# Reordered steps in the second attention: sums turned before the keys' product, turned back before the third maxima

### What is the reference?

```python
Q = (query @ Wq).reshape(b, q_len, G, Hpg, dh)       # 4 groups of 4 heads, dh = 32
K = (key @ Wk).reshape(b, kv_len, G, dh)
V = (value @ Wv).reshape(b, kv_len, G, dh)
Q = Q / math.sqrt(dh)
scores = jnp.einsum('bqghd,bkgd->bghqk', Q, K)
scores = scores + m * rel[None, None, None]          # ALiBi
scores = jnp.where(mask[:, None, None, None, :], scores, neg)
w = jax.nn.softmax(scores, axis=-1)
out = jnp.einsum('bghqk,bkgd->bqghd', w, V)
return out.reshape(b, q_len, G * Hpg * dh) @ Wo
```

### Which lines change?

In each step, the turning of the sums of sequence b-1 moves from after the second maxima to after the first, ahead of the keys' product and of the fourth scores. The turning back moves from after the fourth maxima to before the third, directly after the fourth scores. VectorE takes the quotients before the keys' low part and the columns' low part before the fourth maxima; ScalarE takes the columns before the values. RING follows.

```diff
@@ the ring's order
-    RING += [("m", n, i) for n in _later for i in range(2)] + [("o", n, 0) for n in _last]
-    RING += [("m", n, i) for n in _later for i in range(2, AHEAD - 1)] + [("c", n, 0) for n in _last]
-    RING += [("m", n, AHEAD - 1) for n in _later]
+    RING += [("m", n, 0) for n in _later] + [("o", n, 0) for n in _last]
+    RING += [("m", n, 1) for n in _later] + [("c", n, 0) for n in _last]
+    RING += [("m", n, i) for n in _later for i in range(2, AHEAD)]
@@ ScalarE
                     exponents(b, 3)
+                    if b:
+                        columns1(b - 1)
                     if b + 3 < B:
                         values1(b + 3)
-                    if b:
-                        columns1(b - 1)
@@ VectorE
                     if later:
                         largest(b + 2, 0)
+                    if b:
+                        quotient1(b - 1)
                     if b + 3 < B:
                         keys1(b + 3)
                     if later:
-                        largest(b + 2, 1)
-                    if b:
-                        quotient1(b - 1)
-                    if later:
-                        for i in range(2, AHEAD - 1):
+                        for i in range(1, 3):
                             largest(b + 2, i)
                     if b:
                         columns1(b - 1)
                     if later:
-                        largest(b + 2, AHEAD - 1)
+                        for i in range(3, AHEAD):
+                            largest(b + 2, i)
@@ TensorE
                     scores(b, 2)
                     if later:
                         largest(b + 2, 0)
+                    if b:
+                        turn_sums(b - 1)
                     if b + 3 < B:
                         keys1(b + 3)
-                    scores(b, 3)
                     if later:
                         largest(b + 2, 1)
+                    scores(b, 3)
                     if b:
-                        turn_sums(b - 1)
+                        turn_back(b - 1)
                     if later:
                         largest(b + 2, 2)
                     if b + 3 < B:
                         values1(b + 3)
                     if later:
                         largest(b + 2, 3)
-                    if b:
-                        turn_back(b - 1)
-                    if later:
                         largest(b + 2, 4)
```

### What does the profiler show before the change?

How to read it: one execution, slowest core, us unless ns; L and a number is a source line. 1 busy time by engine, 2 the same in 40 slices (tenths; PEclk the granted TensorE clock), 3 DMA queues, 4 the chain that set the end, 5 groups by cost and what they waited for, 6 DMA issues and landing times.

```text
span 1776.4 us, 34600 instructions
## 1 busy us (share of the span) xinstructions
PE 1654.0 (93%) x13867; PEld 1061.6 (60%) x13867; DVE 1069.8 (60%) x1902; ACT 715.9 (40%) x1126; POOL 314.9 (18%) x330
## 2 busy tenths in 40 slices
PE   1979999999799999999999987999988899999999
PEld 0446666666555577876455554555543565787764
DVE  4745555555466587774563644666653667777755
ACT  2331222222143277774222342555541433777631
POOL 0010111111050212112130111111100502212154
PEclk9999999999899999999999997999997999999999
DMA  5011111111122288975222034333201123888734
GB/s 211 1 34 35 35 35 35 35 35 34 42 90 101 97 285 319 318 247 155 77 84 76 18 90 120 90 91 88 75 15 62 67 102 125 313 318 303 251 109 144
DMA packets 86652, 211.48 MB, mean 119 GB/s; under 512 B 17913, under 2 KB 42041, under 8 KB 85497
## 3 DMA queue, kind: packets, MB, share of 16 engines
q1 hardware_dynamic: 62800, 159.73, 27.0%
q0 software_dynamic: 9280, 30.42, 5.5%
q10 hardware_dynamic: 14448, 19.55, 3.1%
HBM read 173.05 MB, written 31.99 MB: 115 GB/s over the span
## 4 chain that ended last, share of the span: by engine, by line
PE 86%; DVE 6%; ACT 3%; issue 2%; ACTq 1%; DMA 1%; SPq 0%; POOL 0%; DVEq 0%
PE psum L1960 55%; PE psum L2197 7%; PE psum L2242 6%; PE psum L2387 4%; PE psum L2083 3%; PE psum L2332 2%; PE psum L2068 2%; PE psum L2371 2%; DVE work L1868 2%; PE psum L2216 1%; PE psum L2094 1%; ACTq L921 1%; PE psum L1973 1%; DVE work L1700 1%; DMA work<-in_ctxT 1%
## 5 line engine op out<-in xcount | busy, mean ns | idle before, releaser
L1960 PE MATMUL psum<-big,work 128*128 128x256 f16 (+3 forms) x2880 | 259.6, 251 | 7.6 <-DVE big L1780 7.4
L1960 PEld LDWEIGHTS psum<-big,work 128*128 128x128 f16 (+1 forms) x2880 | 240.5, 106 | 33.8 <-issue 10.4
L1960 PE MATMUL psum<-nT_hi,work 128*128 128x400 f16 (+1 forms) x1088 | 212.4, 338 | 0.3 <-issue 0.3
L1960 PE MATMUL psum<-wproj,work 128*128 128x512 f16 (+3 forms) x1152 | 163.7, 302 | 5.6 <-DVE wproj L1855 5.6
L1960 PE MATMUL psum<-work,wproj 128*128 128x361 f16 x960 | 159.6, 322 | 6.8 <-issue 5.3
L1960 PEld LDWEIGHTS psum<-nT_hi,work 128*128 128x128 f16 (+1 forms) x1088 | 110.4, 102 | 78.0 <-issue 6.2
L2197 PE MATMUL psum<-work,big 128*128 128x512 f16 (+3 forms) x663 | 149.3, 384 | 5.2 <-DVE x L1747 4.5
L1868 DVE TENSOR_REDUCE work<-psum 100x2 f32<-100x722 f32 x128 | 112.8, 903 | 46.9 <-PE psum L2332 45.7
L1960 PEld LDWEIGHTS psum<-wproj,work 128*128 128x128 f16 (+1 forms) x1152 | 96.7, 110 | 66.9 <-DVE wproj L1855 6.0
L1960 PEld LDWEIGHTS psum<-work,wproj 128*128 128x128 f16 x960 | 93.3, 99 | 65.6 <-issue 7.2
L2242 PE MATMUL psum<-work,big 128*128 128x512 f16 (+1 forms) x576 | 130.9, 379 | 0.0
(11 more groups left out here) (222 smaller groups left out, 2590.7 us busy)
## 6 DMA issues: line engine op xcount, KB each, us to landing
wproj<-in_w_expert SPq DMA_DIRECT2D x40, 704.0 KB, 6.0
work<-in_w_expert SPq DMA_DIRECT2D x40, 704.0 KB, 5.7
work<-in_ctxT SPq DMA_DIRECT2D x32, 722.0 KB, 4.5
wproj<-in_w_expert SPq DMA_DIRECT2D x20, 768.0 KB, 5.6
work<-in_w_expert SPq DMA_DIRECT2D x20, 768.0 KB, 7.0
ys_d<-big ACTq DMA_DIRECT2D x24, 512.0 KB, 6.8
xn_d<-norm SPq DMA_DIRECT2D x26, 256.0 KB, 2.0
big<-in_w_attn SPq DMA_DIRECT2D x6, 1024.0 KB, 13.0
```

The costliest lines, as they stand in the source:

```text
L1960: ins = nc.tensor.matmul(dst, stationary(sh, k), moving(mh, k), start=n == 0, stop=n == total - 1)
```

### What were the times without the change?

| | before |
|---|---|
| time, median of 3 runs | 1769.01 us (1768.25 to 1778.95) |
| time of the profiled execution | 1778.28 us |
| its span | 1776.4 us |
| TensorE busy | 1654.0 us (93%) |
| VectorE busy | 1069.8 us (60%) |
| ScalarE busy | 715.9 us (40%) |
| second attention's loop | about 1117 to 1355 us of the span |
| TensorE busy from 1180 to 1240 us | 56.9 of 60 us |
| granted TensorE clock from 1120 to 1300 us | 1.00 |
| granted TensorE clock from 1340 to 1360 us | 0.62 |

### What was predicted before the run?

The prediction took TensorE to set the time in the second attention's loop. Middle steps +2 us, last two steps -3 us and the clock's 1 us gain sum to -2 us: 1767 us, range 1760 to 1776.

### What happened to the run time?

About level: a run takes 0.26% less time than it did.

The change takes 1767.31 us (median of 20 runs, 1765.19 to 1771.49) against 1770.43 us for the kernel before (20 runs, 1767.67 to 1778.95): 3.1 us less by the medians. The ratio is 0.9974, with a 95% interval from 0.9963 to 0.9986. The ratio lies further down than the medians because 7 of the 20 runs of before are long executions, above 1774 us, and none of the change's; the first trace of before is such an execution (span 1776.4 us). The other 13 runs of before have a median of 1769.26 us, 1.95 us above the change's. The time is within 1%, lower, and clear of the noise.

What follows compares the result with a forecast made beforehand.

Steps and rivals of the forecast that it cites:

- TensorE's waits in the last two steps: Last two steps: the sums' turning fills the 1.35 us wait, quotients run under the 1.18 us one; about -1.4 us a step.
- the term for the clock: Last two steps: with fewer waits TensorE's halved clock may stay up, worth 0 to 6 us, taken as 1 us.
- the fifth maxima's wait: Middle steps: this wait for VectorE's reduction goes, as the turning back comes two units earlier; -0.66 us a step.
- the third's grows by 0.5: Middle steps: the third maxima's wait grows 0.5 us, as the turning back (0.51 us) replaces the sums' turning (1.04) as filler.
- a new one of 0.3 us: Middle steps: the next step's first maxima also wait for the fourth's reduction, about +0.3 us.
- The chain behind the wait: Middle steps, after the keys' product: high part 0.47 us, low part 0.54, reduction 0.90; keeps its length, about 2.1 us.
- 12 us as the most there was to win: Middle steps: only waits can move, at most 0.92 us in each of some 13 steps, 12 us in all.
- The strongest way to the other side: Middle steps: ScalarE's or VectorE's later order adds 0.4 us wait to each of 13 steps, giving 1774 us; no separate chance.

### Why was the prediction right?

The forecast was 1767 us, from 2 us less than before; 1767.31 us was measured, 3.1 us less by the medians (1770.43 us before in the same comparison) and 1.95 us less than the median of the 13 of before's 20 runs that lie below 1774 us. The mechanism, TensorE's waits in the last two steps, was right. That the number came out so close is in part luck: the term for the clock wasn't there, and errors within the last two steps cancelled.

**The main cause is the last two steps.** They have neither keys' and values' products nor, from the last transposition of the maxima on, any maxima, so TensorE waits there for exponents (1.35 us) and for quotients (1.18 us). With the sums turned ahead of the fourth scores, that turning (1.04 us) runs under the exponents, and the quotients under the fourth scores. With the new order in these two steps alone the kernel took 1766.77 us against 1770.08, and the traces show 3.09 us less from the last transposition of the maxima to the output product (22.53 against 25.62 us). The prediction said 1.4 us a step, 3 us in all. The sum is right and the split was not: step 14, the last but one, gives 1.07 us, because the next step's scores then wait 0.80 us for the fourth exponents, a wait that the prediction didn't have, and step 15 gives 2.02 us, because nothing follows it that needs them at once. Nor does the turning fill the whole first wait: 0.48 us of it is left.

**The middle steps give nothing, and why.** The prediction said that the fifth maxima's wait of 0.66 us goes, that the third's grows by 0.5 and that a new one of 0.3 us appears in the next step: 0.15 us longer, 2 us in all. Measured: the 0.66 goes, the third's grows from 0.26 to 0.79 us, the new one is 0.19 us, and a step takes 15.66 us in place of 15.57, 1.15 us in all over twelve steps. That is read from the traces; with the new order in the middle steps alone the median was 0.7 us below before (1768.99 against 1769.72 us, interval of the ratio up to 1.0004), and its runs had a mean granted clock of 0.980 where before had 0.978 to 0.979. By an estimate (0.001 of the granted clock is about 1.8 us at half clock) that can hide the 1.15 us. The chain behind the wait was named rightly: the third maxima wait for the second's reduction, which stands behind the keys' high part (0.47 us) and low part (0.54 us) and takes 0.90 us itself. From the end of the keys' product to the third maxima it is 1.95 us before and after, where the prediction said about 2.1. When in the kernel after VectorE alone was changed, this reduction ahead of the low part, the recorded wait vanished, the step fell to 15.13 us and the kernel to 1761.59 us, against 1770.08 before. So in these steps, where the prediction named 12 us as the most there was to win, the change exchanged one wait for another of the same size, and of those 12 us the other order of VectorE takes about 5 (0.43 us a step).

By the Trainium skill (Perfetto Trace Analysis, Optimization Strategy) the way is to find the gaps of the limiting engine and the semaphore that each waits for; here the releaser named in the trace led to the 0.79 us. The same section says that a gap which repeats can mean too few buffers. In this kernel a gap of that kind, 0.79 us in each middle step, closed with the buffers unchanged, by another order of VectorE alone.

**The clock's term was mis-sized.** The prediction read the turning back's 0.90 us in step 14, against 0.51 us in a middle step, as a halved clock, and took 1 us of gain from it (0 to 6). The reading is right for that execution, which was a long one (above 1774 us, like 7 of 20 of before). A second trace of the unchanged kernel has the same waits there and a granted clock of 1.00 from 1320 to 1340 us (2.4 GHz), where the first had 0.88 and 0.78; its turning back takes 0.54 us. With throwaway transpositions in both waits, the kernel took 1769.57 us against 1769.72. So in the last two steps of a usual execution, like the second trace, this term is nothing; in the first trace it was 7.2 us (32.77 against 25.62 us), more than the 6 allowed. Nor did the change keep the clock up: in its own trace the same stretch took 24.22 us, 1.7 us more than the 22.53 at full clock.

By the Trainium skill (TensorE: Matmul & The Clock Gate, Part 1) the clock has two levels, 1.2 and 2.4 GHz, and how many matmuls at a kernel's start run at the lower one differs from run to run. These traces agree on the levels (a weighing took 4.27 or 2.24 us); the difference from run to run they show near the end of the second attention.

Whether the change also makes the long executions rarer isn't settled. They are 7 of 20 before and none of 20 after in the first comparison, 3 of 29 and 1 of 12 before in the two later ones, and none in the 25 runs of the three other kernels with the new order in the last two steps. But the kernels with the new order only in the middle or with filled waits had none in 24 either.

**Left out of the prediction was step 13,** the one before the last two. It has maxima but no keys or values. In the new order its fourth maxima wait 1.48 us for the columns, and the third 0.19 us; before, TensorE waited there 1.05 us for exponents and then 0.45, 0.31 and 0.25 us in the ring. From its transposition to the first weighing behind it the old order took 8.09 us (1309.64 to 1317.73) and the new one 7.83 (1310.35 to 1318.18, in the trace of the kernel with the new order in the last three steps), both still at full clock, as their scores take 0.67 us. So its share is about 0.26 us. Added up from the traces, the change gives 3.09 and 0.26 us less and 1.15 us more: 2.2 us less, near the 1.95 us.

The strongest way to the other side, a new wait of 0.4 us in each middle step from the later exponents, did not come: the fourth scores start 4.00 us after the transposition in place of 2.78, and still in the middle steps TensorE waits for nothing but the reductions of the maxima. Its 1774 us was added to the time before and not to the forecast; 13 times 0.4 us on top of 1767 us is 1772 us.

### What carries over to other kernels?

In a software pipeline look at the last steps, where the work that used to cover the waits has run out: moving one finished piece of work (1.04 us) ahead of an instruction that waits gave 3.1 us in two steps, while the same move in the full steps lost 0.1 us a step. Before moving work on the limiting engine to close a wait, follow the wait's own chain on the other engines: if the chain keeps its length, the wait only shows up elsewhere, and the cheaper cure can be to reorder the engine that it runs through (0.53 us a step here). A trace of one execution may hold a stretch at half clock that the usual execution doesn't have; a second trace of the unchanged kernel tells.

### What did the runs show of the hardware that was not expected?

The unchanged kernel, at the same waits, took 25.62 us and 32.77 us for the stretch from the last transposition of the maxima to the output product in two executions, with granted clocks of 1.00 and 0.78 between 1330 and 1340 us and 0.88 and 0.56 between 1340 and 1350. The twelve matmuls of a weighing took 2.24 us at the one level and 4.27 us at the other. The waits do not tell in which step the clock falls: one step earlier, with waits of 1.05, 0.45, 0.31 and 0.25 us in both executions, it was the other way round, 15.19 us with a granted clock of 0.83 from 1310 to 1320 us in the first named and 13.68 us with 1.00 in the second. Over a whole execution the three of 29 near 1778 us had a mean granted clock of 0.972 to 0.974, the other 26 one of 0.977 to 0.981. Eight more transpositions in each wait of the last two steps left the time as it was (ratio 0.9998, interval 0.9984 to 1.0011).
